# Slot attention with a mixture-of-experts layer: fp32 down products in three of four groups, and five homes for raw context

**Profile.** The page is one execution under the profiler, slowest core; times in us unless marked ns, Lnnn a source line. Parts: engine busy times, 40 slices in busy tenths (PEclk is TensorE's granted clock), DMA queues, the critical chain, the costliest instruction groups (busy, mean ns, idle before and its releaser), DMA issues.

```text
span 754.9 us, 28479 instructions
## 1 busy us (share of the span) xinstructions
PE 608.2 (81%) x12300; PEld 523.8 (69%) x12300; DVE 638.9 (85%) x1382; ACT 494.2 (65%) x972; POOL 488.2 (65%) x427
## 2 busy tenths in 40 slices
PE   2475799987778699996877689996777779998797
PEld 1365799984456699995455589995445579998475
DVE  4686799997996899997997789998897799998675
ACT  2775377774887467764887456765786746765575
POOL 6783488876666288886676178886586258886100
PEclk9967799997999899997899899999898999999799
DMA  9874100000796700000595720000298400000000
GB/s 190 178 192 124 43 3 4 4 4 13 161 217 120 177 7 4 3 4 15 116 216 125 164 59 3 5 4 2 60 236 173 86 15 3 4 3 4 1 1 14
DMA packets 89928, 52.05 MB, mean 69 GB/s; under 512 B 75907, under 2 KB 84755, under 8 KB 89803
## 3 DMA queue, kind: packets, MB, share of 16 engines
q1 hardware_dynamic: 89803, 50.23, 30.7%
HBM read 30.29 MB, written 0.92 MB: 41 GB/s over the span
## 4 chain that ended last, share of the span: by engine, by line
DVE 44%; PE 17%; issue 15%; POOL 10%; ACT 8%; DMA 4%; SPq 1%; DVEq 0%; ACTq 0%; POOLq 0%
DVE score_ps L1187 8%; DVE soft L1182 5%; DVE top L1176 4%; DVE inv_sum L1234 4%; DMA ctx_raw<-in_ctx_dram 4%; POOL ctx_raw L911 4%; PE score_ps L568 4%; POOL ctx_rstd L907 3%; DVE ctx_rows L1028 3%; DVE hidden L1306 2%; DVE rden L1197 2%; DVE ssq L1024 2%; PE upd_ps L422 2%; PE upd_ps L555 2%; DVE npre L1213 2%
## 5 line engine op out<-in xcount | busy, mean ns | idle before, releaser
L970 POOL TENSOR_TENSOR attn<-soft,attn 125x672 f16<-125x672 f32 x96 | 140.7, 1467 | 43.1 <-ACT attn L797 43.1
L568 PEld LDWEIGHTS score_ps<-w_t,hidden 128*128 128x128 f16 x1536 | 99.5, 104 | 82.6 <-DVE hidden L1306 72.1
L986 POOL TENSOR_TENSOR soft<-soft,rden 125x672 f32<-125x672 f32 x88 | 115.5, 1312 | 63.5 <-DVE rden L1197 63.5
L568 PE MATMUL score_ps<-w_t,hidden 128*128 128x128 f16 x1536 | 115.9, 230 | 42.3 <-DVE hidden L1306 41.9
L492 PE MATMUL score_ps<-qk,ctx_cols 128*128 128x56 f16 x3456 | 106.9, 188 | 10.6 <-DVE rden L1197 6.8
L492 PEld LDWEIGHTS score_ps<-qk,ctx_cols 128*128 128x128 f16 x3456 | 98.3, 96 | 11.7 <-issue 10.4
L797 ACT CAST attn<-soft 125x672 f16<-125x672 f32 x96 | 71.2, 745 | 43.6 <-POOL soft L986 42.2
L810 ACT ACTIVATE soft<-soft 125x672 f32<-125x672 f32 x96 | 73.1, 761 | 30.9 <-DVE soft L1182 30.5
L911 POOL TENSOR_TENSOR ctx_raw<-ctx_raw,ctx_rstd 125x1536 f32<-125x1536 f32 x30 | 87.7, 2922 | 3.5 <-DVE normed L1066 1.4
L1176 DVE TENSOR_REDUCE top<-score_ps 125x12 f32<-125x672 f32 x96 | 79.1, 824 | 6.3 <-PE score_ps L492 6.3
L506 PE MATMUL upd_ps<-attn,ctx_rows 126*128 126x56 f16 x2304 | 77.5, 189 | 7.8 <-DVE h L1229 4.7
(11 more groups left out here) (166 smaller groups left out, 1358.8 us busy)
## 6 DMA issues: line engine op xcount, KB each, us to landing
ctx_raw<-in_ctx_dram SPq DMA_DIRECT2D x30, 672.0 KB
soft<-in_L_ffn_w_dram SPq DMA_DIRECT2D x16, 256.0 KB, 5.3
ctx_raw<-in_ctx_dram SPq DMA_DIRECT2D x30, 78.0 KB
x_in<-in_x_dram SPq DMA_DIRECT2D x4, 224.0 KB, 3.1
out_dram<-acc SPq DMA_DIRECT2D x4, 224.0 KB, 2.5
attn<-in_ctx_dram SPq DMA_DIRECT2D x1, 672.0 KB
hidden<-in_ctx_dram SPq DMA_DIRECT2D x1, 672.0 KB
ctx_cols<-ctx_rows SPq DMA_TRANSPOSE x24, 7.2
```

The source lines that it names most:

```text
L568: mm = pe.matmul(score_ps[:, 2 + e % 2, t * D:(t + 1) * D], hidden[:, n % HRING, hp, t * ROWS:t * ROWS + D], w2_t[:, wp, e, c * D:(c + 1) ...
L970: nc.gpsimd.tensor_tensor(attn[0:TP, s % 3, LO], soft[0:TP, s % 4], attn[0:TP, s % 3, HI], ALU.subtract).then_inc(attn_ready, 1)
L986: nc.gpsimd.tensor_tensor(a, a, rden[0:TP, s % 2].unsqueeze(2).to_broadcast([TP, CHUNKS, SLOTS]), ALU.mult).then_inc(soft_ready, 1)
```

**Timings so far.**

| what | value |
|---|---|
| median of 3 runs | 760.55 us (755.18 to 761.46) |
| profiled execution: its own time | 756.93 us |
| profiled execution: span | 754.9 us |
| PE (TensorE matmul) busy | 608.2 us (81%) |
| DVE (VectorE) busy | 638.9 us (85%) |
| ACT (ScalarE) busy | 494.2 us (65%) |
| POOL (GpSimd) busy | 488.2 us (65%) |
| mean granted TensorE clock | 0.92 of full |

**Task.**

```python
# cross attention: 3 rounds; slots = layernorm(x)
Pn = rmsnorm(ctx, input_norm_w); k = Pn @ Wk.T; v = Pn @ Wv.T
for _ in range(3):
    q = rmsnorm(slots, slot_norm_w) @ Wq.T
    attn = softmax(einsum('bkd,bmd->bkm', q, k) * SCALE, axis=-2)
    attn = attn / (sum(attn, axis=-1) + 1e-6)
    slots = gru_cell(einsum('bkm,bmd->bkd', attn, v), slots, ...)
x = x + slots
# FFN: 8 experts, top 2 by router, hidden width 512
y = layernorm(x)
for e in range(8):
    w = weight of expert e for each row (0 if it is not among the top 2)
    out += w[:, None] * (gelu(y @ w1[e].T) @ w2[e].T)
x = x + out
```

**Patch.** In the first three groups gelu writes fp32 into the hidden ring, and the down product is an fp32 matmul of that with unsplit fp32 weights. In the last group the split form stays; its w2 is split during the stage, high part on ScalarE and low part on GpSimd, into the memory of the raw context homes. The raw context has five homes in every group: three of its own, the memory of `attn`, and that of `hidden` (setup) or `soft` (later groups). In the setup w2 is copied once in fp32, without a split. Some of the preparation steps move by one or two chunks.

```diff
-RAW = 3
-FIRST_RAW = 5
+RAW = 5
+RAW_TILES = 3
...
-        w2_t = sb("w2_t", [128, 2, EXPERTS, HIDDEN], F16)
+        w2_t = sb("w2_t", [128, EXPERTS, HIDDEN])
...
+            r = b % RAW
+            if r < RAW_TILES:
+                return ctx_raw[:, r]
+            if r == RAW_TILES:
+                spare_home = attn[:, :, :, :, :].rearrange("p s h c k -> p (s h c k)").bitcast(F32)
+            elif j == 0:
+                spare_home = hidden[:, :, :, :].rearrange("p r h w -> p (r h w)").bitcast(F32)
+            else:
+                spare_home = early
...
+                if b >= RAW:
                     wait(sp, rows_ready, nth(j, PAIR, b - RAW + 1))
+                elif j > 0 and b == RAW_TILES:
+                    wait(sp, upd_ready, nth(j - 1, STEPS, STEPS))
+                elif j > 0 and b == RAW_TILES + 1:
+                    wait(sp, attn_ready, nth(j - 1, STEPS, STEPS))
+                elif j > 0:
+                    wait(sp, rows_ready, nth(j - 1, PAIR, b + RAW + 1))
...
             def up(i, n):
                 e, c = divmod(n, HC)
-                wait_reuse(pe, hid_ready, i, CH, n - 3)
+                if i == NPAIR - 1:
+                    wait_reuse(pe, hid_ready, 0, CH, n - 3)
+                elif n > 3:
+                    wait(pe, gelu_ready, nth(i, CH, n - 3))
...
             def down(i, n):
...
-                wait(pe, hid_ready, nth(i, CH, n + 1))
+                wait(pe, gelu_ready, nth(i, CH, n + 1))
+                if c == 0:
+                    wait_reuse(pe, mixed, i, EXPERTS, e - 1)
+                for t in range(RT):
+                    mm = pe.matmul(score_ps[0:ROWS, 2 + e % 2, t * D:(t + 1) * D],
+                                   hidden32[:, n % HRING, t * ROWS:(t + 1) * ROWS], w2_t[:, e, c * D:(c + 1) * D],
+                                   start=(c == 0 and t == 0), stop=(c == HC - 1), skip_group_check=True)
+                mm.then_inc(down_ready, 1)
+
+            def last_down(i, n):
+
+                e, c = divmod(n, HC)
+                wait(pe, hid_ready, n + 1)
+                if c == 0:
+                    wait(pe, w2_lo_ready, e + 1)
...
-                                       w2_t[:, wp, e, c * D:(c + 1) * D], start=(c == 0 and t == 0 and k == 0),
+                                       w2_split[:, wp, e, c * D:(c + 1) * D], start=(c == 0 and t == 0 and k == 0),
...
+                def split_down_weights(e):
+                    if e == 0:
+                        wait(act, rows_ready, nth(NPAIR - 1, PAIR, PAIR))
+                    nc.scalar.copy(w2_split[:, HI, e, :], w2_t[:, e, :]).then_inc(w2_hi_ready, 1)
...
                 for n in range(CH):
                     wait(act, up_ready, nth(i, CH, n + 1))
-                    nc.scalar.activation(up_home(n), up_home(n), ACT.Gelu, scale=1.0 / W_UP).then_inc(gelu_ready, 1)
-                    if n >= 1:
-                        hid_hi(n - 1)
+                    if more:
+                        wait_reuse(act, down_ready, i, CH, n - HRING + 1)
+                    home = hidden32[:, n % HRING, 0:PW] if more else up_home(n)
+                    nc.scalar.activation(home, up_home(n), ACT.Gelu, scale=1.0 / W_UP).then_inc(gelu_ready, 1)
                     e, c = divmod(n, HC)
+                    if not more:
+                        if c == 0:
+                            split_down_weights(e)
+                        if n >= 1:
+                            hid_hi(n - 1)
...
-                        if n == 2:
+                        if n == 0:
                             rows_hi(i + 1, 0)
-                        if e >= 1 and c == 0:
+                        if e >= 1 and c == 1:
                             rows_hi(i + 1, e)
...
+                    for e in range(EXPERTS):
+                        wait(pool, w2_hi_ready, e + 1)
+                        nc.gpsimd.tensor_tensor(w2_split[:, LO, e, :], w2_t[:, e, :], w2_split[:, HI, e, :],
+                                                ALU.subtract).then_inc(w2_lo_ready, 1)
...
-                    if 1 <= n <= CH:
+                    if 1 <= n <= CH and not more:
...
-                    if e >= 1 and c == 2:
+                    if e >= 1 and c == 3:
                         wait(dve, down_ready, nth(i, CH, HC * e))
...
-                        if n == 3:
+                        if n == 1:
                             rows_lo(i + 1, 0)
-                        if 1 <= e < PAIR and c == 1:
+                        if 1 <= e < PAIR and c == 2:
                             rows_lo(i + 1, e)
```

More of the change, by code:

```diff
@@ L61, in sem @@
             return stack.enter_context(nc.semaphore(name))
-        ctx_raw = sb("ctx_raw", [128, RAW, CHUNKS, D])
+        ctx_raw = sb("ctx_raw", [128, RAW_TILES, CHUNKS, D])
         ctx_rows = sb("ctx_rows", [128, PAIR, 2, CHUNKS, D], F16)
@@ L157, in slot_attention_moe @@
         ctx_loaded = [sem(f"ctx_loaded{r}") for r in range(RAW)]
-        first_loaded = [sem(f"first_loaded{b}") for b in range(PAIR)]
         tails_ready = sem("tails_ready")
@@ L185, in slot_attention_moe @@
         wtile_hi = sem("wtile_hi")
+        w2_hi_ready, w2_lo_ready = sem("w2_hi_ready"), sem("w2_lo_ready")
         normed_ready, normed_turned, cols_ready = sem("normed_ready"), sem("normed_turned"), sem("cols_ready")
@@ L302, in raw_home @@
         def raw_home(j, b):
[L304 to L310, removed]
-        def wait_ctx(eng, j, b):
[L313 to L316, removed]
+            r = b % RAW
[7 more added lines that the diff above has]
+                spare_home = early
+            return spare_home[:, 0:CHUNKS * D].rearrange("p (c d) -> p c d", c=CHUNKS)
+        def wait_ctx(eng, j, b):
+            wait(eng, ctx_loaded[b % RAW], nth(j, 2 * DMA * raw_uses(b), 2 * DMA * (b // RAW + 1)))
+        hidden32 = hidden[:, :, :, :].rearrange("p r h w -> p (r h w)").bitcast(F32)\
+            .rearrange("p (r w) -> p r w", r=HRING)
+        w2_split = ctx_raw[:, :, :, :].rearrange("p r c d -> p (r c d)").bitcast(F16)[:, 0:2 * EXPERTS * HIDDEN]\
+            .rearrange("p (h e w) -> p h e w", h=2, e=EXPERTS)
         def batch_of(i, b):
@@ L327, in load_ctx @@
                 src = ctx[batch_of(j, b):batch_of(j, b) + 1].rearrange("o (p c) d -> p (o c) d", c=CHUNKS)
[L328 to L333, removed]
-                    wait(sp, rows_ready, nth(j, PAIR, b - RAW + 1))
[L335 to L338, removed]
+                loaded = ctx_loaded[b % RAW]
+                if b >= RAW:
+                    wait(sp, rows_ready, nth(j, PAIR, b - RAW + 1))
+                elif j > 0 and b == RAW_TILES:
[4 more added lines that the diff above has]
+                    wait(sp, rows_ready, nth(j - 1, PAIR, b + RAW + 1))
                 raw = raw_home(j, b)
@@ L365, in _ @@
             sp.dma_start(router_raw[:], router).then_inc(router_loaded, DMA)
-            zeros = w2_t[0:128 - TP, :, :, :].rearrange("p h e w -> p (h e w)")[:, 0:2 * CHUNKS * D]
+            zeros = w2_t[0:128 - TP, :, :].rearrange("p e w -> p (e w)").bitcast(F16)[:, 0:2 * CHUNKS * D]
             sp.wait_ge(zeros_ready, 1)
@@ L658, in body @@
                     pe.wait_ge(wtile_copied, 2 * WTILES)
-                    pe.wait_ge(zeros_ready, 2)
                 wait(pe, y_split, nth(i, 2, 2))
@@ L663, in body @@
                         up(i, n)
-                    if n >= DOWN_LAG:
+                    if n >= DOWN_LAG and more:
                         down(i, n - DOWN_LAG)
+                    elif n >= DOWN_LAG:
+                        last_down(i, n - DOWN_LAG)
                     if more and n == 4 * HC + 2:
@@ L761, in _ @@
                 for t in wtiles_at(k):
-                    act.wait_ge(wtile_turned, t + 1)
-                    w = w1_t if t < WTILES else w2_t
-                    nc.scalar.mul(w[:, HI, t % WTILES, :], score_ps[:, t % 4, :], W_UP).then_inc(wtile_hi, 1)
+                    if t < WTILES:
+                        act.wait_ge(wtile_turned, t + 1)
+                        nc.scalar.mul(w1_t[:, HI, t, :], score_ps[:, t % 4, :], W_UP).then_inc(wtile_hi, 1)
                 if k == 2:
@@ L859, in body @@
                 act.preload_act_table(ACT.Gelu)
+                def split_down_weights(e):
+                    if e == 0:
+                        wait(act, rows_ready, nth(NPAIR - 1, PAIR, PAIR))
+                    nc.scalar.copy(w2_split[:, HI, e, :], w2_t[:, e, :]).then_inc(w2_hi_ready, 1)
                 def hid_hi(n):
                     wait(act, gelu_ready, nth(i, CH, n + 1))
+                    if n == 0:
+                        wait(act, zeros_ready, 2)
                     wait_reuse(act, down_ready, i, CH, n - HRING + 1)
@@ L890, in body @@
                     act.preload_act_table_set(EXP_TANH)
-                hid_hi(CH - 1)
+                else:
+                    hid_hi(CH - 1)
             for i in range(NPAIR):
@@ L937, in first_rstd_h @@
                     .then_inc(h_rstd_ready, NG)
```

(22 more changed lines are left out.)

**Outcome.** Faster: a run takes 5.4% less time than it did.

The kernel with the change takes 717.85 us (median of 4 runs, 715.48 to 720.12), the kernel before 759.7 us (median of 4, 755.18 to 761.46). The ratio is 0.9457, with a 95% interval of 0.9405 to 0.9510: 5.4% faster, about 42 us between the medians. The profiled execution took 720.12 us, its span is 718.4 us.

A forecast was written before the change was run, and what follows sets the result against it. It took the three earlier feed-forward stages as held by TensorE's wait for split activations, then by TensorE's fp32 pace: 51 us plus some 9 makes 60 a stage, 9 less, times three, 28 us; 733 us, range 716 to 748.

The forecast's parts named there:

- TensorE is not the limit of the three stages: First three feed-forward stages: 2.17 us a chunk against 1.23 in the last group; TensorE waits 42.3 us over the run.
- a down step of about 1.0 us: Down product, first three groups: four fp32 products in eight instructions take about 1.0 us for 0.64.
- a chunk of 1.6 us: First three feed-forward stages: with the fp32 down step, TensorE needs 1.6 us a chunk for 1.23.
- a stage of 60 us: Each of the first three feed-forward stages falls to 60 us, 9 less.
- the forecast gain of 28: Three feed-forward stages that prepare a next context: 9 us less each, together 28 us.
- the stage's time was worked out as TensorE's: First three feed-forward stages: 32 chunks make 51 us; queries, turns, start and low-clock stretches add some 9.
- two context loads ahead of the stage: First three feed-forward stages: two context loads come earlier, DMA engines being full from 194 to 203; no separate size given.
- The strongest case against: Fp32 down products: TensorE at half clock, a chunk 2.5 us or more, kernel about 795 us; slower given 0.06.
- The last group: Last feed-forward stage: its weight split may lose 1 us.
- the setup: Setup before the groups: may gain 1 us.

**Why the prediction was right, and what in it was not.**

**Right: the direction, the place and the range.** 733 us was forecast, with a range of 716 to 748 and a chance of 0.89 for faster by over 1%; 717.85 us was measured. It was said that TensorE is not the limit of the three stages that prepare a next context, since the last group went at 1.23 us a chunk and these at 2.17. The gain lies there: the three stages lost 40.2 us (the whole span lost 36.5, other stretches giving a little back), and TensorE's wait before the down products of these stages fell from 41.1 to 1.6 us.

**The main cause** is two parts of the change that work only together: the cast and the subtraction of the activations are gone from ScalarE and VectorE, and the steps that prepare the next group's context stand elsewhere among the chunks (those of element 0 two chunks earlier, those of the other elements one chunk later). The runs make a square:

| | preparation at its old places | moved |
|---|---|---|
| split made | 757 to 760 us (the kernel before) | 758.5 us |
| no split, fp16 products, three homes | 751.6 us | 717.3 us |
| no split, fp32 products, five homes | 749.9 us | 717.85 us |

Removing the split alone gives 6 to 8 us (the 751.6 is a single run), moving the steps alone nothing, both 41 to 42. Why the old places hold the faster chunks back is read from the traces of the kernel after with the steps put back. Its first stage is 10.7 us longer. First, the subtraction of element 0 falls on GpSimd's scaling, takes 4.21 us instead of 1.76, and the scalings from element 2 to 5 come 3.9 us later (a short GpSimd step that falls on the next subtraction, 1.66 us for 0.22, gives the rest); ScalarE, which works in program order, stands at the cast (5.36 us at one of them, 0.61 us in the kernel after; 17.9 against 9.8 us over the stage), and no gelu runs. Second, the cast of element 5 stands ahead of the step that the next group's queries need; TensorE waits 5.0 us for that step, and the gelu after it 4.33 us for TensorE. In the kernel after TensorE does not wait there. The square shows that the moved steps are needed; how the 10.7 us divide among them is not shown.

**The term that was too large: a down step of about 1.0 us, and with it a chunk of 1.6 us and a stage of 60 us.** Where nothing else holds them, four fp32 products take 0.87 us (231.00 to 231.87), and a chunk 1.44 us, not 1.6. The estimate came from three fp32 products in 0.90 us, which holds the end of the last one (eight instructions show as 1.04 us, but the next product starts after 0.87), and from eight instructions in 2.00 us at the low clock. The same eight, on the same shapes, took 1.11 us in the kernel after. The stages measured 56.3 to 56.4 us. The three together lost 40.2 us where 28 was forecast; these 12 us are most of the 14 that separate the forecast gain of 28 from the measured 42.

**The step that was wrong in kind: the stage's time was worked out as TensorE's** (32 chunks of 1.6 us make 51, and 9 for the rest). The size came near (with 1.44 us a chunk the same sum gives 55), but that is a coincidence: TensorE's pace does not set it. With twelve fp16 products for the four of fp32, and so less TensorE work a chunk (1.23 us), the stages took 55.7 to 55.8 us and the kernel 717.3: nearly as long as with fp32. What sets most of it, by the chain of waits, is the preparation of the next context: square on ScalarE, sum on VectorE, root and scaling on GpSimd, cast, subtraction. The chain of waits of the kernel after, part of stage 1 (start, duration, what; pieces left out are marked):

```profile
190.24 1.76 DVE ssq L1063
...
192.07 0.22 POOL ctx_ms L941
...
192.36 2.28 POOL ctx_rstd L942
...
194.71 2.75 POOL ctx_raw L946
...
199.03 3.87 POOL ctx_rstd L942
...
202.97 2.76 POOL attn L946
...
205.75 1.48 ACT ctx_rows L713
```

Roots and scalings follow each other, and the products of the chunks come into the chain only at 229.99; the last 9 us of the stage are TensorE's. The run with fp16 products and the moved steps has the same chain, within 0.1 us, up to 230.02:

```profile
192.40 2.28 POOL ctx_rstd L917
...
194.75 2.75 POOL ctx_raw L921
...
199.06 3.87 POOL ctx_rstd L917
```

No run makes the work of GpSimd smaller, so that it sets the pace is read from these chains and not tested by itself. TensorE is near the limit all the same (9.00 of 9 us busy from 194 to 203 with fp32, 8.80 with fp16). The fp32 form uses time that TensorE had left over; it does not make the gain, and at this pace it costs about 0.6 us a stage.

**A part that was counted and brings nothing: two context loads ahead of the stage.** The DMA engines were full from 194 to 203, and the chain of waits before had a load of 5.30 us in it (193.83 to 199.14). Yet the kernel before with five homes took 756.28 us (ratio 0.9978, interval 0.9946 to 1.0009), and the change without them 717.32. A busy queue was taken as a cause, but of that load ScalarE stood only 1.52 us, and 1.8 us of the whole stage for loads.

**A part that was overlooked: the moved steps.** They were in the diff and in no term of the sum. Without them the same kernel takes 749.94 us, outside the stated range. The forecast was right partly by luck: by its reasoning, which counted the split and the loads only, that kernel would have got 733 us as well.

**The strongest case against** (TensorE at half clock through the fp32 products, about 795 us) did not come: in the stretch from 194 to 203, full of fp32 products, the granted clock was 1.00, 2.4 GHz, where the kernel before had 0.82 with TensorE waiting in between. The last group moved as forecast, +1.1 us where 1 more was; the setup did not, +0.3 us where 1 less was, which is small.

**What to carry to other kernels.**

When work is taken off an in-order engine, look next at what that engine will now reach too early, and at what stands behind that step and is needed elsewhere, and move the step in the same change: here either half alone gave at most 8 us, and both gave 41. Judge the limit of a stage by a run that makes the suspected engine's work smaller, not by its busy share: TensorE was busy for 9.00 of 9 us in the middle of the stage, and 15% less work for it a chunk moved the stage by 0.6 us. A load in the chain of waits of a busy stage is not a gain until a run shows it: here 5.30 us of load stood in the chain, and taking its cause away gave nothing that could be measured.

**What the runs showed of the hardware that was not expected.**

A VectorE operation with both inputs in SBUF and a GpSimd operation can hold each other up. The subtraction of the context took 1.76 us by itself and 4.21 us when it started 0.15 us after a GpSimd scaling of 2.75 us. The other way round, the root on GpSimd took 2.27 to 2.29 us by itself and 3.86 us when it started 0.03 us after that subtraction:

```profile
199.00 1.76 DVE L1067 TENSOR_TENSOR ctx_rows<-ctx_raw,ctx_rows 125x1536 f16<-125x1536 f32 x1 [0.66 <-ACT ctx_rows L713]
199.03 3.86 POOL L942 TENSOR_TENSOR ctx_rstd<-ctx_ms,mhalf 125x12 f32<-125x12 f32 x1
```

It is not so for every overlap. A root that was already running when the subtraction started delayed neither of them:

```profile
192.36 2.27 POOL L942 TENSOR_TENSOR ctx_rstd<-ctx_ms,mhalf 125x12 f32<-125x12 f32 x1
192.71 1.76 DVE L1067 TENSOR_TENSOR ctx_rows<-ctx_raw,ctx_rows 125x1536 f16<-125x1536 f32 x1 [0.72 <-ACT ctx_rows L713]
```

In these rows it is the one that starts second that pays, but not behind a running root. The root has 12 elements a partition and the scaling 1536, so the second may pay only while the first still moves data; that is inferred, no run here isolates it. The sum in VectorE that ran at 196.63 to 198.35, with one input, left GpSimd's two small operations at 197.42 and 197.77 at their usual lengths (0.20 and 1.01 us):

```profile
196.63 1.72 DVE L1063 TENSOR_REDUCE ssq<-ctx_cols 125x12 f32<-125x1536 f32 x1
...
197.42 0.20 POOL L955 TENSOR_TENSOR row_var<-mv,var_eps 112x4 f32<-112x4 f32 x1
...
197.77 1.01 POOL L956 TENSOR_TENSOR row_rstd<-row_var,mhalf 112x4 f32<-112x4 f32 x1
```

The Trainium skill, in GPSIMD Engine Reference, section 1 (Specifications), says that GpSimd's SBUF interfaces are shared with VectorE, with contention from VectorE instructions in a 2-port mode or with two SBUF inputs. The first rows agree, with 4.21 against 1.76 us on VectorE and 3.86 against 2.27 us on GpSimd; the root that was already running shows that an overlap alone is not enough.

The fp32 products of a 128x112 stationary side with 128 columns came at 0.109 us an instruction (0.87 us for eight), between fp16 products and at full clock: the granted clock was 1.00 from 229.5 to 238.5 in the kernel after.
